# Moving the context turn and the keys ahead of the flag's branch in a one-core attention and mixture-of-experts kernel

### What does this kernel compute?

```python
x = x + xattn(layernorm(x), ctx, ctx, mask)   # x: 4 x 256 x 128, ctx: 4 x 512 x 128, 16 heads of 64
x = x + moe(layernorm(x))                     # 8 experts, top 1, hidden 512
# xattn: q, k, v = split_heads(n @ Wq + bq, ctx @ Wk + bk, ctx @ Wv + bv)
#        softmax(where(mask, -inf, q k^T / 8)) v, heads joined, @ Wo + bo
# moe:   p = softmax(n @ w_gate + b_gate); e = argmax(p)
#        out = (relu(n @ W1[e] + b1[e]) @ W2[e] + b2[e]) * max(p)
```

### Which lines change?

Part of the short branch moves in front of the flag's branch, and the step list is put in a new order.

- **POOL** makes its constants first and issues `bk`, `bq`, `bv` after them. `b1` gets rows, a semaphore and a transposed copy of its own (`b1_rows`, `b1_T`), and is issued last.
- **SP** holds the second half of `x`, and all DMAs behind it, until `far_min_ready`.
- **PE** drops the second `warm_up`. In its place, before it looks at the flag: the context turn, `keys 0`, `keys 1`, a wait for the three biases, their transpose, `keys 2`, `keys 3`.
- **ACT** drains the context and the biases before it looks at the flag.
- **The list** starts with the keys' drains and `wq_turn`; `x_turn 0` follows `fold 0`, `score 0` follows `fold 2`, and `values 0` and `fold 3` come behind `score 0`. `b1_turn` (PE) and `b1_drain` (ACT) stand near `vo 0`. From `values 3` on the order is the old one.

```diff
-        ctx_turn | x_statistics 0 | mask_bias | ctx_drain | keys 0 | x_power 0 | bias_turn | keys 1 | bias_drain
-        wq_turn 0 | bias_column | x_normalise 0 | keys 2 | wq_drain 0 | keys_drain.s 0 | wq_turn 1 | keys_drain.s 1
-        keys_drain.s 2 | fold 0 | fold_drain.s 0 0 | values 0 | fold 1 | x_statistics 1 | wq_drain 1 | values_drain.v 0
-        fold_drain.s 0 1 | fold_drain.s 1 0 | keys 3 | fold 2 | x_turn 0 | keys_drain.v 3 | x_power 1 | fold_drain.s 1 1
-        x_drain.s 0 | fold 3 | fold_drain.v 2 1 | routing_constants | score 0 | fold_drain.s 3 0 | fold_drain.v 2 0
-        x_normalise 1 | fold_drain.s 3 1 | values 1 | score 1 | score 2 | values 2 | max 0 | exp 0 | max 1 | inverse 0
-        score 3 | x_turn 1 | values_drain.v 1 | exp 1 | x_bo | multiply 0 | max 2 | exp 2 | max 3 | score 4 | inverse 1
+        x_statistics 0 | mask_bias | x_power 0 | wq_turn 0 | keys_drain.s 0 | keys_drain.v 1 | x_normalise 0
+        bias_column | wq_drain 0 | wq_turn 1 | keys_drain.s 2 | fold 0 | keys_drain.v 3 | wq_drain 1 | routing_constants
+        x_turn 0 | fold_drain.s 0 0 | fold 1 | x_drain.s 0 | fold_drain.v 0 1 | fold_drain.s 1 0 | fold_drain.v 1 1
+        fold 2 | score 0 | x_statistics 1 | values 0 | x_power 1 | fold_drain.s 2 0 | fold 3 | fold_drain.v 2 1 | max 0
+        exp 0 | fold_drain.v 3 0 | fold_drain.s 3 1 | values 1 | score 1 | values_drain.v 0 | x_normalise 1 | max 1
+        values 2 | score 2 | inverse 0 | x_bo | multiply 0 | exp 1 | max 2 | values_drain.v 1 | score 3 | x_turn 1
+        exp 2 | max 3 | score 4 | inverse 1 | max 4 | inverse 2 | x_drain.v 1 | multiply 1 | multiply 2
...
+            load_x(0)
+            sp.wait_ge(far_min_ready, 1)
+            load_x(1)
...
-            pool.dma_start(bias_rows[FT:2 * FT, :], bk.rearrange("(m p) -> m p", p=P)).then_inc(biases_loaded, 16)
-            pool.dma_start(bias_rows[0:FT, :], bq.rearrange("(m p) -> m p", p=P)).then_inc(biases_loaded, 16)
-            pool.dma_start(bias_rows[2 * FT:3 * FT, :], bv.rearrange("(m p) -> m p", p=P)).then_inc(biases_loaded, 16)
-            pool.dma_start(bias_rows[3 * FT:NB, :], b1.rearrange("e (c p) -> (e c) p", p=P)).then_inc(biases_loaded, 16)
             pool.memset(ident[:], 0.0).then_inc(cleared, 1)
...
             pool.memset(normed[:, :, 0], 1.0).then_inc(consts_made, 1)
+            pool.dma_start(bias_rows[FT:2 * FT, :], bk.rearrange("(m p) -> m p", p=P)).then_inc(biases_loaded, 16)
+            pool.dma_start(bias_rows[0:FT, :], bq.rearrange("(m p) -> m p", p=P)).then_inc(biases_loaded, 16)
+            pool.dma_start(bias_rows[2 * FT:3 * FT, :], bv.rearrange("(m p) -> m p", p=P)).then_inc(biases_loaded, 16)
...
+            pool.dma_start(b1_rows[:], b1.rearrange("e (c p) -> (e c) p", p=P)).then_inc(b1_loaded, 16)
...
             act.activation(first_exp[:], ones[0:1, 0:1], ACT.Exp)
+            act.wait_ge(ctx_turned, 1)
+            act.activation(ctx_T[:, 0:KEYS], tail_bank[:, 0:KEYS], ACT.Copy).then_inc(ctx_drained, 1)
+            act.wait_ge(biases_filled, 1)
+            act.activation(bias_T[:], bias_bank[:, 0:NB], ACT.Copy).then_inc(biases_ready, 1)
+            act.wait_ge(biases_ready, 1)
             act.wait_ge(flag_ready, 1)
...
             last.then_inc(flag_filled, 1)
-            warm_up(banks[0], 4)
+            turn_context()
+            keys(0)
+            keys(1)
+            pe.wait_ge(biases_loaded, 48)
+            pe.transpose(bias_bank[:, 0:NB], bias_rows[:], ident[0:NB, 0:NB]).then_inc(biases_filled, 1)
+            keys(2)
+            keys(3)
             pe.wait_ge(flag_ready, 1)
```

More of the change, by code:

```diff
@@ L118, in xattn_moe @@
         bias_T = sb("bias_T", [P, NB])
+        b1_T = sb("b1_T", [P, E * HC])
         bq_scaled = sb("bq_scaled", [P, FT])
@@ L275, in xattn_moe @@
[L275 to L294, removed]
@@ new lines, in xattn_moe @@
+        values_drain.s 2 | exp 3 | values 3 | turn 1 | score 5 | values_drain.v 3 | max 5 | turn 2 | vo 0 | b1_turn
+        turn_drain.v 2 | turn_drain.v 1 | vo_drain.s 0 0 | b1_drain | turn 0 | exp 4 | score 6 | vo_drain.v 0 1
+        inverse 3 | vo 1 | turn_drain.v 0 | out 0 | max 6 | inverse 4 | dead_rows | exp 5 | score 7 | exp 6 | multiply 3
+        multiply 4 | max 7 | out 1 | x1 0 | turn 3 | inverse 5 | score 8 | vo_drain.v 1 1 | vo_drain.v 1 0 | out 2
+        turn 4 | multiply 5 | turn_drain.v 3 | max 8 | out 3 | turn_drain.v 4 | x1 1 | exp 7 | exp 8 | inverse 6
@@ new lines, in xattn_moe @@
+        turn 5 | multiply 6 | score 9 | inverse 7 | out 4 | turn 6 | turn_drain.v 5 | max 9 | out 5 | turn_drain.v 6
+        multiply 7 | x1 2 | turn 7 | out 6 | score 10 | turn_drain.v 7 | out 7 | max 10 | x1 3 | exp 9 | score 11
+        ln2 0 | max 11 | inverse 9 | inverse 8 | score 12 | exp 10 | h_power 0 | normalise 0 | max 12 | multiply 8
+        score 13 | multiply 9 | exp 11 | inverse 10 | h_T 0 | multiply 10 | turn 8 | h_drain.s 0 | logits 0 | max 13
+        score 14 | turn_drain.v 8 | turn 10 | choose 0 | rank 0 | exp 12 | rank_drain 0 | early_counts | gates 0
@@ new lines, in xattn_moe @@
+        turn 9 | early_counts_read | turn_drain.s 9 | vo 2 | score 15 | vo_drain.s 2 0 | place 0 | max 14 | exp 13
+        inverse 12 | scatter 0 0 | vo_drain.v 2 1 | out 8 | vo 3 | inverse 11 | turn_drain.s 10 | early_table | out 9
+        multiply 11 | turn 11 | x1 4 | multiply 12 | turn_drain.v 11 | inverse 13 | vo_drain.v 3 0 | out 10 | turn 12
+        vo_drain.s 3 1 | scatter 0 1 | max 15 | out 11 | exp 14 | inverse 14 | x1 5 | ln2 1 | multiply 13 | scatter 0 2
+        turn_drain.s 12 | turn 13 | turn_drain.v 13 | out 12 | h_power 1 | multiply 14 | normalise 1 | out 13 | x1 6
@@ new lines, in xattn_moe @@
+        h_T 1 | exp 15 | turn 14 | h_drain.s 1 | logits 1 | ln2 2 | turn_drain.s 14 | scatter 0 3 | h_power 2
+        inverse 15 | multiply 15 | choose 1 | out 14 | normalise 2 | rank 1 | rank_drain 1 | gates 1 | place 1 | turn 15
+        h_T 2 | h_drain.s 2 | turn_drain.v 15 | out 15 | x1 7 | logits 2 | early_stage 0 | choose 2 | late_constants
+        scatter 1 0 | early_slots 0 | scatter 1 1 | ln2 3 | rank 2 | early_stage 1 | rank_drain 2 | h_power 3 | gates 2
+        early_slots 1 | early_turn 0 | normalise 3 | early_turn 1 | early_turn_drain 0 | early_turn_drain 1
@@ L298, in xattn_moe @@
+        early_stage 2 | place 2 | h_T 3 | h_drain.v 3 | early_slots 2 | scatter 2 0 | logits 3 | early_hidden 0
+        choose 3 | gates 3 | early_turn 2 | rank 3 | early_hidden 1 | rank_drain 3 | place 3 | early_turn_drain 2
+        counts | early_relu 0 | scatter 3 0 | early_result 0 | early_hidden 2 | late_table | early_relu 1
+        early_result 1 | early_relu 2 | early_finish 0 | early_result 2 | early_finish 1 | early_finish 2
         """
         short_steps = [(step.split()[0], *map(int, step.split()[1:])) for step in SHORT_STEPS.replace("\n", "|").split("|") if step.strip()]
-        SIGNALS = ("ctx_turn", "ctx_drain", "keys", "keys_drain", "wq_turn", "wq_drain", "bias_column", "x_turn", "x_drain", "fold",
+        SIGNALS = ("keys_drain", "wq_turn", "wq_drain", "bias_column", "x_turn", "x_drain", "fold",
@@ L885, in claim @@
                     free_when[id(bank)] = [(signal, value)]
-                def keys(i):
-                    if i == 0:
-                        pe.wait_ge(wk_loaded, 16)
-                        pe.wait_ge(*done("ctx_drain"))
+                for i in range(FT // 2):
                     claim(banks[i], *done("keys_drain", i))
-                    for c in range(2):
-                        m = 2 * i + c
-                        last = pe.matmul(banks[i][:, c * KEYS:(c + 1) * KEYS], wk_sb[:, m * P:(m + 1) * P], ctx_T[:, 0:KEYS],
-                                         start=True, stop=True)
-                    last.then_inc(short["keys"], 1)
+                claim(tail_bank, ctx_drained, 1)
+                claim(bias_bank, biases_ready, 1)
                 def turn_queries(i):
@@ L994, in short_attention @@
                 for kind, *at in short_steps:
-                    if kind == "ctx_turn":
-                        pe.wait_ge(tail_loaded, 16)
-                        claim(tail_bank, *done("ctx_drain"))
-                        for b in range(B):
-                            last = pe.transpose(tail_bank[:, b * TAIL:(b + 1) * TAIL], ctx_tail[:, b, :], ident[0:TAIL, 0:TAIL])
-                        last.then_inc(short["ctx_turn"], 1)
-                    elif kind == "bias_turn":
-                        claim(bias_bank, biases_ready, 1)
-                        turn_biases()
-                    elif kind == "keys":
-                        keys(*at)
+                    if kind == "b1_turn":
+                        claim(out_bank, b1_ready, 1)
+                        turn_b1()
                     elif kind == "wq_turn":
@@ L1173, in full_attention, with turn_context, keys @@
                         expert_ranks(at, ranks_bank(at))
+            def turn_context():
```

(13 more changed lines are left out.)

52 lines of the change are left out of this document (24 added, 28 removed).

### What does the profiler show before the change?

How to read it: one execution, slowest core, us unless ns; L and a number is a source line. 1 busy time by engine, 2 the same in 40 slices (tenths; PEclk the granted TensorE clock), 3 DMA queues, 4 the chain that set the end, 5 groups by cost and what they waited for, 6 DMA issues and landing times.

```text
span 132.3 us, 2880 instructions
## 1 busy us (share of the span) xinstructions
PE 105.5 (80%) x791; PEld 84.0 (63%) x791; DVE 78.7 (59%) x267; ACT 75.9 (57%) x376; POOL 54.1 (41%) x85
## 2 busy tenths in 40 slices
PE   0689999999999999399999775489799997996000
PEld 0577666556688874176679664289699996995000
DVE  0245847558789748955698865744764776675000
ACT  0415535999999958583699446346307673753000
POOL 6521490233332603530576756233163364575400
PEclk9999999999999999965899999757999999999955
DMA  3989999999999700000000002000033233000100
GB/s 83 362 242 324 276 275 276 273 209 224 396 319 290 244 4 0 0 0 5 20 19 11 20 20 82 23 20 20 5 88 97 64 68 91 22 18 21 31 5 2
DMA packets 17625, 15.06 MB, mean 114 GB/s; under 512 B 1289, under 2 KB 14773, under 8 KB 17601
## 3 DMA queue, kind: packets, MB, share of 16 engines
q1 hardware_dynamic: 16096, 11.99, 35.9%
q10 hardware_dynamic: 704, 1.70, 3.9%
q0 software_dynamic: 800, 1.10, 2.6%
HBM read 8.92 MB, written 6.19 MB: 114 GB/s over the span
## 4 chain that ended last, share of the span: by engine, by line
PE 54%; DVE 16%; POOL 9%; issue 7%; ACT 7%; POOLq 0%; DVEq 0%
PE bank L990 8%; PE bank L864 8%; ACT probs L691 5%; PE bank L967 5%; PE bank L794 5%; PE bank L976 5%; PE bank L874 4%; POOL out_x L567 4%; DVE normed L1291 3%; PE bank L917 3%; PE bank L894 3%; PE bank L942 3%; PE bank L817 2%; POOL token_rows L500 2%; PE bank L964 1%
## 5 line engine op out<-in xcount | busy, mean ns | idle before, releaser
L691 ACT ACTIVATE probs<-bank,neg_max 128x64 f32<-128x64 f32 x128 | 38.2, 397 | 2.6 <-DVE neg_max L1441 2.5
L691 ACT ACTIVATION_READ_ACCUMULATOR probs<-bank,neg_max 128x1 f32 x128 | 33.1, 291 | 0.0
L530 POOL TENSOR_TENSOR probs<-probs,inv_sum 128x512 f32<-128x512 f32 x16 | 16.5, 1040 | 20.5 <-DVE inv_sum L1447 20.5
L623 ACT ACTIVATE w_qkv<-bank,b_stage 128x128 f32<-128x128 f32 x52 | 14.8, 371 | 9.2 <-PE bank L864 9.2
L990 PEld LDWEIGHTS bank<-vo,probs_T 128*128 128x128 f32 x128 | 15.8, 191 | 5.4 <-issue 2.9
L990 PE MATMUL bank<-vo,probs_T 128*128 128x128 f32 x128 | 17.8, 282 | 1.3 <-DVE probs_T L1451 1.0
L967 PE MATMUL bank<-zero_padded,normed_T 128*128 128x512 f32 x32 | 17.2, 621 | 0.0
L874 PE MATMUL bank<-w_sb,w_qkv 128*128 x104 | 14.2, 280 | 1.1 <-DVE vo L1600 0.8
L567 POOL DMA_INDIRECT out_x<-vo,token_of x10 | 10.2, 1021 | 11.9 <-DVE vo L1603 6.3
L1441 DVE TENSOR_REDUCE neg_max<-bank 128x8 f32<-128x512 f32 x16 | 10.9, 683 | 4.9 <-PE bank L967 4.8
L509 POOL DMA_INDIRECT regions<-token_rows,row_of x8 | 8.3, 1033 | 13.6 <-DVE token_rows L1335 12.8
(11 more groups left out here) (156 smaller groups left out, 178.2 us busy)
## 6 DMA issues: line engine op xcount, KB each, us to landing
regions<-empty_row SPq DMA_DIRECT2D x1, 4224.0 KB, 26.0
w_sb<-in_L_ffn_W SPq DMA_DIRECT2D x1, 2048.0 KB, 27.2
vo<-regions SPq DMA_DIRECT2D x15, 66.0 KB, 1.8
x_tok<-in_x SPq DMA_DIRECT2D x2, 256.0 KB, 5.2
w_qkv<-in_L_xattn_Wk ACTq DMA_DIRECT2D x1, 512.0 KB, 5.2
w_qkv<-in_L_xattn_Wq ACTq DMA_DIRECT2D x1, 512.0 KB, 7.8
w_qkv<-in_L_xattn_Wv ACTq DMA_DIRECT2D x1, 512.0 KB, 8.8
wo_sb<-in_L_xattn_Wo SPq DMA_DIRECT2D x1, 512.0 KB, 10.1
```

The lines of the kernel that those rows point to most:

```text
L530: pool.tensor_tensor(p, p, inv, ALU.mult).then_inc(short["multiply"], 1)
L623: act.activation(hidden[:, i % 2, c * P:(c + 1) * P], banks[i % 2][:, c * P:(c + 1) * P], ACT.Relu, bias=b1_stage[:, i % 3, c:c + 1]).then ...
L691: last = act.activation(probs[:, n % 2, g, c], score_bank_of(h)[:, c], ACT.Exp, bias=neg_max[:, n % 2, g, i:i + 1], accum_out=row_sum[:, n ...
```

### What were the times without the change?

| | us |
|---|---|
| three runs | 133.16, 135.95, 136.19 (median 135.95) |
| the profiled execution | 134.09, of which 132.3 is the span from its first to its last instruction |
| busy in the span | PE 105.5, DVE 78.7, ACT 75.9, POOL 54.1 |
| mean granted TensorE clock of the span | 0.921 |

### Did it help?

Change in run time: -1.0%.

The changed kernel takes 133.38 us (median of 20, 131.74 to 136.36) against 134.97 for the kernel before (median of 20, 133.16 to 136.46): a ratio of **0.990, 95% interval 0.986 to 0.993**. The profiled execution took 132.36 against 134.09, with a span of 130.6 against 132.3 and a granted clock of 0.932 against 0.921. Executions over 1.5% above the fastest of their kernel stay out of all ratios here, which compare on one chip, and the profiles of after_again, order_fixed, before_gap_filled and no_hold are of such executions; medians are of all executions.

What follows compares the result with a forecast made beforehand. PE's nearly unbroken list of work from the first key to the end of attention was taken as the bound. -0.4 us at the end of `score 1` and +0.15 for `b1_turn`, some -0.3 from 135.0, gave 134.7; range 132.3 to 136.9.

Steps and rivals of the forecast that it cites:

- the gap that eats the early score: Ahead of `score 1`: PE waits some 1.3 us because `max 0` stands behind `x_statistics 1` on DVE; `score 1` ends at 23.65.
- flag and branch: Flag near 4.6, DVE in the branch at 5.65; costs PE nothing, as `keys 2` and `keys 3` cover it.
- The biases: PE's new wait ahead of the bias transpose: `bv` lands at 9.0; rival that this wait vanishes: 133.4 us, chance 0.20.
- the clock's rise: PE during the first keys: early rise ends all four at 11.3, rise at 9.1 at 12.0; middle 11.7 taken.
- the front's 0.75 us: From the start to `fold 0` on PE: it starts at 13.2 against 13.97, 0.75 us earlier.
- the prediction's own signs of being wrong: Gap ahead of `score 1` missing, `keys 2` starting well off 9.2, or keys at 0.5 us an instruction.
- PE's clock rises late: Rival: rise only after `keys 3`, `fold 0` at 16.4, total 137.8 us; half that delay 136.4; chance 0.12.
- the later slow stretch: From 57.0 to 63.6, clock 0.50, about 3.3 us; gone 131.4 us, chance 0.10; one more 138.0, chance 0.03.

Runs made afterwards that it cites:

- after_again: The changed kernel once more, no edit, for a second profile; ratio to the kernel before 0.994 (0.991 to 0.998).
- order_fixed: Changed kernel with `fold 3` right behind `score 0`, its drains ahead of `exp 0`, `x_statistics 1` behind `score 1`; median 134.47 us, no ratio.
- before_gap_filled: Kernel before with eight unread warm-up products on PE ahead of the first `h_T`; ratio to the kernel before 0.996 (0.988 to 1.004).
- no_hold: Changed kernel without SP's wait ahead of the second half of `x`; ratio to the kernel before 0.988 (0.982 to 0.995), median of all eleven 135.01 us.
- order_only: Kernel before up to the branch, then all four keys at the list's head and the new order; ratio to the kernel before 1.001 (0.997 to 1.004).
- front_only: Changed kernel's front with the old order of folds, values and scores behind it; ratio to the kernel before 0.989 (0.983 to 0.996).
- stat_late: Changed kernel with `x_statistics 1` and `x_power 1` moved behind `max 0`; ratio to the kernel before 1.007 (1.000 to 1.014).
- consts_first: Kernel before with POOL's four DMAs put behind its constants; ratio to the kernel before 1.008 (1.004 to 1.012).
- bridge: Changed kernel with three more warm-up products where PE waits ahead of `keys 0`; ratio to the kernel before 0.995 (0.990 to 0.999).

### Why was the prediction right, and where not?

The forecast was 134.7, 0.3 us less; measured is 1.6 less by the medians and 1.73 in the profiled pair. The range held the time and the direction was right, but the size was too small, and the profiled gain came from a place to which the forecast gave nothing. The front and the new order, which the forecast added up, cancel in the profiled pair. That direction and range held is therefore in part luck.

**Right in size, not in its cause: the gap that eats the early score.** 1.3 us were predicted ahead of `score 1`, with the sentence "DVE's order makes it": statistics, fold drain, `max 0`, then `exp 0` and a fold drain on ACT. It measured 1.33, and the chain passes through these steps. order_only shows it without the front, front_only the front without it. But `max 0` started at 19.31, only 0.38 us after `score 0` had ended (18.93; the prediction had 0.8), and without the statistics (stat_late) the gap still was 0.99. Most of it is ACT's order, `exp 0` of 2.48 us ahead of the drain; order_fixed, which turns that round, closes it. `score 1` ended at 24.48, 0.4 behind the 24.06 of before instead of 0.4 ahead, mostly because `fold 0` came 0.7 us later than predicted.

**Right: flag and branch.** The flag stood at 4.41 (4.6 predicted), DVE in the branch at 5.44 (5.65), and no wait for the branch showed on PE.

**The biases did not bind.** `bv` landed at 3.12 + 5.6 = 8.72 (9.0), but PE reached the transpose only at 10.17, not 9.2. What held it was the next term.

**Mis-sized: the clock's rise.** The sum took the middle between a rise before `keys 0` and one at 9.1. The granted clock's records show the rise at 9.1 in before, at 10.5 in after, and nowhere before 8.3 in fourteen profiles; the latest are 14.4 and 15.3. (The records begin with this rise, and ahead of it the table by stretches reads 1.00; the lower level shows in the durations, 0.63 us for an instruction of the keys instead of 0.38.) So `keys 0` and `keys 1` took 3.78 us, near the 4.24 of the low level, `fold 0` started at 13.88 (13.2 predicted), and the front's 0.75 us was gone. Two of the prediction's own signs of being wrong came true with it: `keys 2` started at 10.47 instead of 9.2, and the keys took 0.47 us an instruction. In seven of the nine profiles with the new front the rise came later than 9.1, the latest that the sum had. The rise at 15.3 in consts_first is the rival "PE's clock rises late", in a neighbour of the changed kernel. ("Without a pause since 4.50" holds only up to the rise: PE then waited 0.56 us ahead of `keys 0` at 9.87.) The kernel before has a late case too: before_gap_filled has the same front and its clock rose at 14.4. That may be why executions of before spread from 132.8 to 136.8 at one mean clock (0.916 to 0.922 in the 27 listed with after_again), since the records leave out what is ahead of the rise; no profile of a long one exists.

**Mis-sized: the later slow stretch.** It had 0.10 for gone, 0.03 for added, and 3.3 us as its price, taken from PE's work at full clock. In the six profiles with 6.8 us of it the stage takes 26.1 to 26.5 us, in the four without it 24.94 to 24.98: all of it costs 1.1 to 1.6 us, since without it PE waits for DVE. With 3.4 us of it the stage takes 24.9 to 25.1, so half of it gone brings as much. "Nothing in the change aims at it" was true and no reason: the stretch lasts 0, 3.4 or 6.8 us in these profiles, with edits far from it.

For the profiled pair this is the gain; **for the mean it is not shown**. Of the 32 listed executions of the changed kernel the ratios count twenty: 17 with a mean clock of 0.929 or more (median 132.5), and three with less (133.21 to 133.55). The thirteen counted ones of before that are listed with after_again have 0.918 to 0.922 (median 133.7). So most of the gain goes with a higher mean clock. But the mean does not tell this stretch from the second one: 6.8 and 6.8 us give 0.921 in before, 3.4 and 10.2 give 0.917 in stat_late. And front_only was at 132.05 to 132.45 with 0.901 to 0.904.

**Still open.** What makes the stretch 0, 3.4 or 6.8 us long was not settled. The work ahead of `h_T` took it away in all three profiles that had it; but front_only has none either, with the same idle time of 2.0 us ahead of `h_T` as before and after. What sets the hour of the first rise is open too. stat_late and order_fixed could be tried again with `x_bo` put behind `x_normalise 1`; no run shows what that gives.

### What carries over to other kernels?

Work drawn ahead in PE's list is worth only what the other engines' lists pass on: write down, for the first thing the moved step feeds, what is queued before it on its engine. Compare two profiles stage by stage, from the same event to the same event with equal counts of instructions, before a gain is put down to the edit: in the profiled pair it arose 40 us behind the edit, in a stage whose instructions were the same. Check a cause by taking it away alone: the statistics stood in the chain for over 1 us and made 0.3 us of the gap. And price a slow stretch by the wait that takes its place, not by the engine's busy time.

### What was not expected of the hardware?

**DVE stands still beside POOL.** The groups of `x_normalise 1` in order_fixed and stat_late consist of one long instruction and three short ones. By line, with durations in ns (min, median, max), stat_late:

```profile
L1277 DVE TENSOR_SCALAR normed<-x_tok,mean_var,rstd x4: 334/334/2359, 22.5 to 25.3; 128x127 f32<-128x127 f32 x4
```

The first took 2.36 us and ended at 24.86; `x_bo` on POOL ended at 22.43 + 2.35 = 24.78. In order_fixed it took 2.22 from 24.29 and ended at 26.51, `x_bo` at 26.42. In front_only the first took 1.06 from 18.48 and ended at 19.55, `x_bo` at 19.46. In the kernel after the group began at 22.11, when `x_bo` was at its end (22.22), and all eight instructions took 336 to 343 ns:

```profile
L1276 DVE TENSOR_SCALAR normed<-x_tok,mean_var,rstd x8: 336/340/343, 11.3 to 22.9; 128x127 f32<-128x127 f32 x8
```

In all three the long instruction ends 0.08 to 0.09 us after `x_bo`, however long it is. That fits an instruction that does not run slower, but waits for POOL's. (One takes 0.34 us by itself; if it waits, the trace shows the end of `x_bo` some 0.25 us late, an estimate from these numbers.) The Trainium skill, page "SBUF — State Buffer", section "Who interferes with whom", says this: DVE and GpSimd share one pair of ports under an exclusive lock, a `tensor_scalar` can take a mode that needs it, and whoever comes second is blocked until the first is through. The trace agrees, with 2.36, 2.22 and 1.06 us against 0.34.

**Half of a slow stretch cost nothing.** 3.4 us at 1.2 GHz in the stage behind 55 us gave 24.89 to 25.11 us in four profiles, none gave 24.94 to 24.98 in four others.

**A pause without a releaser.** In bridge PE paused for 1.32 us at 36.3, where an instruction transfer had just run; in order_fixed such a transfer ran at the same place, and PE did not pause. What PE waited for stays open.
